# Two attention layers: GpSimd's part of the keys waits for the maxima's parts, and in layer 1 the turned sums are read ahead of the keys' second part

## The diff under test

GpSimd's subtraction for batch n gets a second wait: from batch 2 of each layer on, it also waits until all four steps of `cut_max` of batch n-2 are done, which VectorE does at the end of the same pipeline step. In ScalarE's step, `read_oT` of layer 1 moves from behind `second_k` to the place in front of it. No operation is added or left out.

```diff
                 for n in range(LAYERS * B):
                     pool.wait_ge(k2_made, n + 1)
+                    if AHEAD <= n < B or n >= B + AHEAD:
+                        pool.wait_ge(m_steps, 4 * (n - AHEAD + 1))
                     pool.tensor_tensor(parts[n % 2][:, 5, :, S:SW], krest[:], parts[n % 2][:, 3, :, S:SW], ALU.subtract)\
                         .then_inc(k3_made, 1)
...
                     if attend:
                         exponentials(m, 2)
                         exponentials(m, 3)
+                    if finish and layer == 1:
+                        read_oT(f)
                     if project:
                         second_k(n)
-                    if finish and layer == 1:
-                        read_oT(f)
```

## The program it belongs to

```python
x = x + tanh(g_xattn[0]) * L0_xattn(layernorm(x), ctx, mask, ...)   # 16 heads of 16, no biases, row mask
x = x + tanh(g_ffn[0])   * L0_ffn(layernorm(x), ...)                # 8 experts, best 2 per batch, exact GELU
x = x + tanh(g_xattn[1]) * L1_xattn(layernorm(x), ctx, ...)         # biases, and an output projection w_o
x = x + tanh(g_ffn[1])   * L1_ffn(layernorm(x), ...)                # GELU by 33 points, fixed point

def L1_xattn(x, context):
    q, k, v = x @ w_q + b_q, context @ w_k + b_k, context @ w_v + b_v     # 16 heads of 16
    weights = softmax(einsum('bqhd,bkhd->bhqk', q, k) / 4, axis=-1)
    return einsum('bhqk,bkhd->bqhd', weights, v) @ w_o + b_o
```

## Where the time went without the edit

| | |
|---|---|
| time, median of 3 runs | 937.79 us (937.38 to 939.45) |
| profiled execution, its own time | 942.33 us |
| span of its trace | 940.3 us |
| mean granted TensorE clock | 0.963 |
| TensorE matmul busy | 884.1 us (94%) |
| VectorE busy | 648.2 us (69%) |
| ScalarE busy | 463.2 us (49%) |
| GpSimd busy | 91.4 us (10%) |
| chain that ended last | PE 68%, DVE 18%, ACT 5%, issue 4%, DMA 3% |

### Its profile

How to read it: one execution, slowest core, us unless ns; L and a number is a source line. 1 busy time by engine, 2 the same in 40 slices (tenths; PEclk the granted TensorE clock), 3 DMA queues, 4 the chain that set the end, 5 groups by cost and what they waited for, 6 DMA issues and landing times.

```text
span 940.3 us, 22316 instructions
## 1 busy us (share of the span) xinstructions
PE 884.1 (94%) x8507; PEld 635.6 (68%) x8507; DVE 648.2 (69%) x1626; ACT 463.2 (49%) x974; POOL 91.4 (10%) x73
## 2 busy tenths in 40 slices
PE   5799999999998999999999989999999999879996
PEld 4366666667567988988888746666666665545553
DVE  4769999889962433233234567898888886468997
ACT  3356576757544221111122327566665574468884
POOL 1100110010100000000000001001001000014442
PEclk9789999999988999999999979999999998899999
DMA  6767777676745434444342574565754543000001
GB/s 155 150 145 160 152 163 149 139 149 150 152 123 165 176 135 164 147 138 175 137 139 102 99 149 79 108 140 113 166 107 83 117 79 62 2 1 1 18 18 35
DMA packets 106711, 109.20 MB, mean 116 GB/s; under 512 B 22735, under 2 KB 98059, under 8 KB 106507
## 3 DMA queue, kind: packets, MB, share of 16 engines
q1 hardware_dynamic: 103291, 105.84, 46.5%
q10 hardware_dynamic: 3316, 1.95, 0.8%
HBM read 60.32 MB, written 1.64 MB: 66 GB/s over the span
## 4 chain that ended last, share of the span: by engine, by line
PE 68%; DVE 18%; ACT 5%; issue 4%; DMA 3%; SPq 0%; POOL 0%; DVEq 0%; ACTq 0%
PE st_ps L979 11%; PE rows_ps L885 8%; PE st_ps L901 7%; PE st_ps L964 6%; PE rows_ps L964 6%; PE o_ps L918 5%; DVE rowmax L1332 4%; PE st_ps L771 3%; PE st_ps L775 3%; PE o_ps L829 3%; PE a_ps L837 3%; DMA stack<-mT 2%; DVE expert_w L1605 2%; PE a_ps L868 2%; DVE expert_w L1626 2%
## 5 line engine op out<-in xcount | busy, mean ns | idle before, releaser
L1332 DVE TENSOR_REDUCE rowmax<-rows_ps 100x1 f32<-100x361 f32 x512 | 247.6, 525 | 59.7 <-PE rows_ps L885 59.1
L575 ACT ACTIVATE probs<-st_ps 128x400 f32<-128x400 f32 (+1 forms) x384 | 165.4, 511 | 112.3 <-PE st_ps L901 111.9
L885 PE MATMUL rows_ps<-stack 96*128 96x361 bf16 x512 | 135.9, 335 | 15.9 <-DVE rowmax L1332 9.1
L492 POOL TENSOR_TENSOR parts<-krest,parts 128x722 bf16<-128x722 f32 x32 | 47.5, 1483 | 728.4 <-ACT parts L548 728.4
L979 PE MATMUL st_ps<-expert_w,stack 128*100 x512 | 116.0, 379 | 0.0
L901 PE MATMUL st_ps<-stack 99*128 99x100 bf16 x1536 | 99.5, 215 | 6.9 <-DMA stack<-mT 5.3
L901 PEld LDWEIGHTS st_ps<-stack 99*128 99x128 bf16 x1536 | 87.3, 102 | 26.1 <-DMA stack<-mT 6.8
L885 PEld LDWEIGHTS rows_ps<-stack 96*128 96x128 bf16 x512 | 42.1, 101 | 92.2 <-DVE rowmax L1332 41.5
L648 ACT ACTIVATE stack<-stack 128x800 f32<-128x800 f32 x32 | 27.9, 870 | 143.1 <-DVE stack L1400 143.1
L979 PEld LDWEIGHTS st_ps<-expert_w,stack 128*100 128x100 f32 x512 | 83.0, 167 | 22.5 <-issue 0.5
L918 PE MATMUL o_ps<-probs,v 128*32 128x100 f32 (+1 forms) x3072 | 93.3, 260 | 0.0
(11 more groups left out here) (166 smaller groups left out, 1343.9 us busy)
## 6 DMA issues: line engine op xcount, KB each, us to landing
stack<-parts SPq DMA_DIRECT2D x256, 172.9 KB, 4.4
stack<-in_e_w SPq DMA_DIRECT2D x21, 1024.0 KB, 5.0
parts<-in_e_w SPq DMA_DIRECT2D x11, 1024.0 KB, 5.1
expert_w<-in_e_w SPq DMA_DIRECT2D x16, 512.0 KB, 4.6
context<-in_ctx SPq DMA_DIRECT2D x32, 192.0 KB, 3.6
context<-in_ctx SPq DMA_DIRECT2D x32, 78.8 KB, 2.9
context<-in_ctx SPq DMA_DIRECT2D x32, 64.0 KB, 2.3
expert_w<-in_f_w SPq DMA_DIRECT2D x2, 1024.0 KB, 6.5
```

Of the source, the lines that this page charges most:

```text
L492: pool.tensor_tensor(parts[n % 2][:, 5, :, S:SW], krest[:], parts[n % 2][:, 3, :, S:SW], ALU.subtract)\
L575: act.activation(probs[c % P_BUFS][0:rows, kt, :], st_ps[0:rows, kt, 0:CHUNK * S], ACT.Exp, scale=SCALE).then_inc(exp_done, 1)
L885: pe.matmul(rows_ps[:, j, 0:SC], stack[r][0:SROWS, of_head(h, 0, 128)], stack[r][0:SROWS, of_head(h, S, SC)], start=True, stop=True).then_ ...
L1332: dve.tensor_reduce(rowmax[:, h:h + 1], rows_ps[0:S, j, 0:SC], AX.X, ALU.max)\
```

## Forecast, written ahead of the run

TensorE was taken to bound both attention layers, so only its removed pauses count. 937.8 - 5.0 (reads) - 1.1 (GpSimd's wait) = 931.7, put at 932.0 us to allow for new waits; range 929.5 to 936.5.

## Timing with the edit

Run time went down by 0.74%.

The changed kernel takes 933.97 us, the median of 6 runs (930.32 to 934.87), against 940.06 us for the kernel before (6 runs, 937.38 to 942.83). The medians are 6.1 us apart. The ratio on record, which is not that of the two medians, is 0.9926, 95% interval 0.9906 to 0.9946: by it about 7.0 us less, between 5.1 and 8.8. The gains of the experiments are worked out from such ratios too. The prediction was 932.0 us, 5.8 us under the 937.8 us known then.

The account below looks back on a forecast made before the run.

Parts of the forecast that it names:

- The reads, forecast 5.0 us: Layer 1: reading the turned sums before the keys' second part ends TensorE's 0.42 us pause at L868; 12 steps, 5.0 us.
- the later second part: Layer 1: second part starts 1.5 us later, delaying GpSimd and stack copies; expected hidden, stack first read about 17 us later.
- GpSimd's wait, forecast 1.1 us: Both layers: GpSimd behind the maxima frees the L1350 cast; little reaches TensorE, whose layer-0 pauses came to 1.0 us; counted 1.1.
- 1.2 us per step: Both layers: VectorE time given back by moving GpSimd's subtraction off the L1350 cast, 1.37 us against 0.17 at shortest.
- The strongest way to slower: GpSimd holds VectorE's addition to x and first row maxima; turn 0.5 us late in 26 steps, reads' gain lost: 945.

## Review

### Why the prediction was right in the total, and where its terms were off

The forecast added two gains: 5.0 us in layer 1, because ScalarE reads the turned sums ahead of the keys' second part, and 1.1 us for GpSimd's wait. A window below is the 12 steps of a layer that both project a batch and finish one, measured from TensorE's second turn of the maxima in the layer to its fourteenth, at a granted clock of 1.00 in every trace.

**The two halves of the change act in different layers.** With GpSimd's wait alone the layer-0 window shortened by 2.43 us and layer 1's not at all; with the reads ahead alone layer 1's shortened by 4.55 us and layer 0's not at all. The whole change took 2.47 and 4.57 us. The main cause is the place of the reads: in layer 1 TensorE no longer waits for ScalarE to finish the keys' second part, and its wait for the reads fell from 5.9 to 0.7 us.

**The total came near in part by luck.** Two errors of opposite sign stand behind it: the reads brought 0.4 us less than their term and the wait 1.4 us more. The sum also started from 937.8 us, where the kernel before measured 940.06 over all its runs, so 932.0 lies 2 us under the measured 933.97 although the gain was forecast too small.

**The reads, forecast 5.0 us, measured 4.57.** The mechanism and the size per step were right: 11 of the 12 steps shortened by 0.41 to 0.48 us. One step grew by 0.07 us. ScalarE's square root for the next layer norm stands behind the second part in that step, so the later second part made it late. Timeline of the changed kernel in that step:

```profile
666.35 1.28 ACT L506 ACT_TABLE_LOAD   x1
...
667.64 0.20 ACT L506 ACTIVATE rstd<-rstd 100x4 f32<-100x4 f32 x1
...
667.88 0.18 DVE L1193 RECIPROCAL rstd<-rstd 100x4 f32<-100x4 f32 x1 [2.23 <-ACT rstd L506]
667.98 0.39 DVE L1304 TENSOR_TENSOR expert_w<-a_ps,expert_w 100x256 f32<-100x256 f32 x1
...
668.52 0.20 PE L785 MATMUL a_ps<-identb,mparts 100*48 100x100 bf16 x1 [0.41 <-DVE expert_w L1304]
```

VectorE waits 2.23 us for the root (0.27 before the change) ahead of its read of the projected output, and TensorE waits 0.41 us for that read. The prediction called the later second part hidden; in the window it was, except in this step.

**GpSimd's wait, forecast 1.1 us, measured 2.47 in 12 steps of layer 0 and nothing in those of layer 1.** The direction was right, but the term rested on a misread row. From 90 to 360 us TensorE's matmul for the turn of the maxima shows 2.1 us of idle time, 1.0 us of it laid to the maxima's last part, and the prediction took that 1.0 us for a sum of small pauses. It is one pause at the end of layer 0, where GpSimd does nothing. It is there in both traces, first before, then after:

```profile
283.08 0.23 PE L783 MATMUL a_ps<-identb,mparts 100*48 100x100 bf16 x1 [1.04 <-DVE mparts L1352]
```

```profile
279.49 0.23 PE L785 MATMUL a_ps<-identb,mparts 100*48 100x100 bf16 x1 [1.04 <-DVE mparts L1354]
```

The pauses that went stand in the row of the weight load of the same turn, which is what waits for the maxima. From 90 to 360 us, before and after:

```profile
L783 PEld LDWEIGHTS a_ps<-identb,mparts 100*48 100x48 bf16 x13 | 1.3, 99 | 6.7 <-DVE mparts L1352 6.4 <-issue 0.3
```

```profile
L785 PEld LDWEIGHTS a_ps<-identb,mparts 100*48 100x48 bf16 x13 | 1.3, 99 | 4.9 <-issue 3.6 <-DVE mparts L1354 1.3
```

One step of layer 0, with the row scores just ahead of the turn, before and after:

```profile
188.99 0.48 PE L885 MATMUL rows_ps<-stack 96*128 96x361 bf16 x2
...
189.57 0.10 PEld L783 LDWEIGHTS a_ps<-identb,mparts 100*48 100x48 bf16 x1 [0.46 <-DVE mparts L1352]
189.57 0.23 PE L783 MATMUL a_ps<-identb,mparts 100*48 100x100 bf16 x1
```

```profile
186.97 0.48 PE L887 MATMUL rows_ps<-stack 96*128 96x361 bf16 x2
...
187.38 0.10 PEld L785 LDWEIGHTS a_ps<-identb,mparts 100*48 100x48 bf16 x1 [0.30 <-issue]
187.38 0.23 PE L785 MATMUL a_ps<-identb,mparts 100*48 100x100 bf16 x1
```

The load's idle time fell from 0.46 us, ended by the maxima, to 0.30 us in which it waits for nothing that the profile shows, and the distance from row scores to turn fell from 0.58 to 0.41 us. Eleven steps shortened by 0.15 to 0.20 us, and one by 0.63 us: there ScalarE's square root had been held by a VectorE addition that follows the late cast. The forecast left that step out. That the cast's hold is the cause, and not the later start of the copies into the stack, is shown by GpSimd's subtraction cut to 8 columns without any wait: the cast took 0.17 us, the copies started earlier, and the layer-0 window took 183.86 us, as with the wait alone.

In layer 1 the load had only those 0.30 us before the change too, although the cast was held there as well, so the wait had nothing to take away:

```profile
657.54 0.10 PEld L783 LDWEIGHTS a_ps<-identb,mparts 100*48 100x48 bf16 x1 [0.30 <-issue]
```

**Right behind the layer-0 window the wait gained once more, which the forecast did not have.** The next step took 16.58 us before and 15.76 with the whole change; with GpSimd's wait alone it took 15.75 us, with the reads ahead alone 16.43, at a granted clock of 0.78 or 0.79 in all four. In the kernel before, TensorE stands there for the transfer of the turned maxima into the stack:

```profile
257.22 1.18 PE L901 MATMUL st_ps<-stack 99*128 99x100 bf16 x12 [0.58 <-DMA stack<-mT]
```

With the wait this pause is gone: SyncE's copies into the stack, which had started 0.69 us ahead of that transfer, start 0.27 us behind it. That the order of the two is the cause is read from the traces and not shown. With GpSimd's instruction cut short the pause is also absent from that step, and the step still took 16.37 us.

**VectorE got its 1.2 us per step back, and as forecast they were worth little.** The cast fell from 1.37 to 0.17 us. With the wait alone VectorE was busy 13.2 us less in the layer-1 window, and the window did not shorten: in the step around 650 us VectorE then waited 1.08 us for TensorE's projection.

**The strongest way to slower happened in part and cost nothing that the windows show.** It said that GpSimd would hold VectorE's addition to x and its first row maxima instead of the cast. In most steps of layer 1 that addition does take 1.46 us in place of 0.48, with the whole change and with the reads ahead alone. But in the kernel before VectorE had 0.86 us of idle time between that addition and its next row maximum. The row maxima were not held (524 ns on the mean, 525 before). The two windows agree with the wait alone plus the reads alone to 0.1 us. The sum of this way is also off: 26 steps of 0.5 us are 13 us and give 950.8; 945 comes out only if the gains of 5.0 and 1.1 us are still taken off, though it calls the reads' gain lost.

**The wait is needed in layer 0 only.** With the reads ahead alone the cast in layer 1 was already at 0.17 us, since GpSimd is released later by the second part itself, and the layer-1 window took 202.72 us against 202.70 with the whole change.

### What to carry to other kernels

On an engine that runs in order, put a short instruction that the bottleneck waits for ahead of a long one that is needed a step later; then look for the step in which something rare, here a square root, stands behind the long one. Before a row of waits is turned into a sum over steps, find its instances in the timeline: a single pause can make up the whole figure. Read the weight loads as well as the matmuls: a matmul can show no wait where its weight load does. Freeing an engine that waits for another is worth what the bottleneck's start-to-start distances lose, not the time that is freed.

### What the runs showed of the hardware

A VectorE instruction that meets a GpSimd instruction can be held to its end, and the hold shows as busy time, not as idle time: the 16-column cast took 1.37 us beside GpSimd's 1.46 us subtraction (they end at 655.65 and 655.61 us), and 0.17 us when that subtraction came later or was cut to 0.22 us.

It depends on the instruction. The addition to x, with both tensors in SBUF, was held: in place of 0.48 us it took 1.46, and ended 0.28 us behind GpSimd's end (651.62 and 651.34 us in the changed kernel). The addition just ahead of it, with one tensor in PSUM, was not: with GpSimd's wait alone it ran its usual 0.42 us inside GpSimd's span, from the timeline of that run:

```profile
649.08 1.47 POOL L494 TENSOR_TENSOR parts<-krest,parts 128x722 bf16<-128x722 f32 x1 [15.49 <-DVE mparts L1354]
...
650.01 0.42 DVE L1304 TENSOR_TENSOR expert_w<-a_ps,expert_w 100x256 f32<-100x256 f32 x1 [1.08 <-PE a_ps L870]
```

The Trainium skill's page "SBUF — State Buffer", section "SBUF: two separate sides", says that VectorE's second pair of ports is shared with GpSimd under an exclusive lock: a VectorE instruction in a mode that uses both ports, or one with two SBUF inputs against a GpSimd instruction that reads SBUF, takes turns with it, and the one that starts first keeps the pair to its end. These rows agree, 1.46 against 0.42 us.

The order counts too. In layer 0 the addition to x starts just ahead of GpSimd in the changed kernel; it keeps its 0.48 us and GpSimd's subtraction takes 1.57 us instead of 1.46, so 0.11 us longer; the two overlap by 0.25 us, which a full block would have cost:

```profile
186.21 0.48 DVE L1315 SCALAR_TENSOR_TENSOR x<-o,tg,x 100x256 f32<-100x256 f32 x1
...
186.44 1.57 POOL L494 TENSOR_TENSOR parts<-krest,parts 128x722 bf16<-128x722 f32 x1 [14.15 <-DVE mparts L1354]
```
